# Graph attention over eight cores: the adjacency stored in the order of its loads

## The chip, the cores and the metric

One Trainium2 chip, all 8 of its cores, one program that each core runs on its own share of the rows. The metric is the time on the device of the slowest core, in microseconds (us).

## The reference, cut to what matters

One layer of graph attention over 8192 nodes with 128 features. The adjacency is a dense 8192 x 8192 matrix of int32 zeros and ones.

```python
Wh = h @ W_w.T
si = Wh @ a1
sj = Wh @ a2
e = si[:, None] + sj[None, :]
e = jnp.where(e >= 0, e, 0.2 * e)
alpha = softmax(jnp.where(adj == 0, -1e9, e), axis=1)
agg = alpha @ Wh
elu = jnp.where(agg > 0, agg, jnp.expm1(agg))
return layer_norm(h + elu, gamma, beta)
```

## The kernel before

Each core owns 1024 rows of the output. It walks over the 8192 columns in 64 tiles t of 128 nodes (the partitions). The host turns the columns for each core so that its own nodes come first, and stores the core's share of the adjacency transposed: a tile is 128 partitions (the nodes that are looked at) by 1024 int32 (the core's own rows), 512 KB.

For a tile three engines work in a row. VectorE makes the weights of the tile in one instruction (`weights`, L618): the larger of two exponentials, masked by the adjacency tile, with which it takes a minimum bit by bit. ScalarE scales the tile's 128 rows of x beforehand (`scale_tile`, L473). TensorE multiplies the 8 blocks of 128 weights with the scaled x (`product`, L302) and adds into eight sums in PSUM, 128 x 129 each. Each product stands as two records in the profile, so a tile has 16. VectorE also scores x: a group of four tiles of x at a time, shortly before those tiles are wanted (L566). The tiles are in three stages (0 to 15, 16 to 39, 40 to 63); at the start of a stage the maximum of the scores and the exponentials are renewed.

All loads are issued by SyncE, on one queue, in the order that `loads_of` writes out:

- x in 16 groups of four tiles (`load_x`, L232, 258 KB each). On the host each group is already one unbroken stretch of memory, 2064 bytes for each partition.
- Tiles 0 to 15 of the adjacency one by one (`load_one`, L236, 512 KB each), with the x groups between them.
- Tiles 16 to 51 in pairs (`load_adj`, L242, 1024 KB each). A pair waits, before it is issued, for VectorE to have used up the tiles that lay in its place (20 buffers).
- Tiles 52 to 63 in two spans each: first the columns of blocks 0 to 4 of all twelve (320 KB each), then those of blocks 5 to 7 (192 KB each), both by `load_end` (L251). VectorE makes their weights in the same order, so that the first five blocks can be finished while the rest are still at work.

In memory the adjacency is `adj_t`, of shape [32, 128, 2, 1024]: 32 pairs of tiles, in each pair 128 partitions, and for each partition the row of the even tile (4 KB) and behind it that of the odd tile. A pair is therefore one unbroken 1 MB. A single tile is 128 rows of 4 KB that lie 8 KB apart, and a span of an end tile is 128 rows of 2560 or 1536 bytes that lie 8 KB apart.

After the products follow, for four parts of the blocks (3, 2, 2 and 1), the copy out of PSUM, a transpose, the projection by W, the exponential and the layer norm (L480 to L700), and the stores (L261).

Of the kernel before, what the change touches and what calls it, by code (L numbers as in the profile page):

```python
# [7 lines left out]
I32 = mybir.dt.int32  # L8
# [6 lines left out]
P = 128  # L15
N = 8192
D = 128
ROWS = N // CORES
NT = N // P
# [5 lines left out]
OWN = ROWS // P  # L25
# [3 lines left out]
BUFS = 20  # L29
# [3 lines left out]
SPANS = [(0, 5), (5, OWN)]  # L33
AHEAD = 4
FIRST_PAIR = 16
# [10 lines left out]
def loads_of():  # L46

    order = [f"x{n}" for n in range(FIRST_GROUPS)] + ["a0", "tail"]
    for t in range(1, FIRST_PAIR):
        if t - 1 in X_AT:  # L50
            order.append(f"x{X_AT[t - 1]}")
        order.append(f"a{t}")
    for t in range(FIRST_PAIR, NT - ENDS, 2):
        for before in (t - 1, t):
            if before in X_AT:
                order.append(f"x{X_AT[before]}")
        order.append(f"a{t}")
    for c in range(len(SPANS)):
        order += [f"{'bc'[c]}{t}" for t in range(NT - ENDS, NT)]
    return order  # L60


PARTS = [(0, 3), (3, 5), (5, 7), (7, 8)]


# [5 lines left out]
def part_of(b):  # L71

    return next(k for k, (b0, b1) in enumerate(PARTS) if b < b1)


def gat_kernel(nc, x_flat, adj_t, a_and_w, w_t_and_rows, out):

    ctx = ExitStack()
    with ctx:  # L79
        def sb(name, shape, dt=F32):  # L80
            return ctx.enter_context(nc.sbuf_tensor(name, shape, dt))
# [4 lines left out]
        def sem(name):  # L86
            return ctx.enter_context(nc.semaphore(name))

        adj_sb = sb("adj_sb", [P, BUFS, ROWS], I32)
# [46 lines left out]

        turn_ps = [(p_one, p_one, p_two, p_one)[k][:, 0:512] for k in range(len(PARTS))]
        proj_ps = [(p_one, p_one, p_two, p_one)[k][:, 512:1024] for k in range(len(PARTS))]

# [6 lines left out]
        one_loaded = [sem(f'one_loaded{k}') for k in range(FIRST_PAIR)]  # L146
# [51 lines left out]
        def acc_of(b):  # L198

            k = part_of(b)  # L200
            n = b - PARTS[k][0]
            return acc[:, k, n * DB:(n + 1) * DB]

        def blocks_of(k, bank):

            count = PARTS[k][1] - PARTS[k][0]
            return bank[:, 0:count * D].rearrange("p (b k) -> p b k", k=D)
# [5 lines left out]
        def span(c):  # L213

            return slice(SPANS[c][0] * P, SPANS[c][1] * P)

        def end_sem(t, c):

            return (early_loaded, late_loaded)[c][t - (NT - ENDS)]
# [7 lines left out]
        @block.sync  # L227
        def _(sp):
            def load_x(n):
                first, count = GROUPS[n]  # L230
                rows = x_flat[first * P * DB:(first + count) * P * DB].rearrange("(p c) -> p c", p=P)
                sp.dma_start(x_sb[:, first:first + count, :].rearrange("p b k -> p (b k)"), rows).then_inc(  # L232
                    x_loaded[n], 16)

            def load_one(t):
                sp.dma_start(adj_sb[:, t, :], adj_t[t // 2, :, t % 2, :]).then_inc(one_loaded[t], 16)  # L236

            def load_adj(t):
                if t >= BUFS:

                    sp.wait_ge(e_ready, t + 1 - BUFS + 1)
                sp.dma_start(adj_sb[:, t % BUFS:t % BUFS + 2, :].rearrange("p a r -> p (a r)"),  # L242
                             adj_t[t // 2, :, :, :].rearrange("p a r -> p (a r)")).then_inc(
                    adj_loaded[t % BUFS // 2], 16)

            def load_end(t, c):

                if c == 0:

                    sp.wait_ge(e_ready, t - BUFS + 1)  # L250
                sp.dma_start(adj_sb[:, t % BUFS, span(c)], adj_t[t // 2, :, t % 2, span(c)]).then_inc(end_sem(t, c), 16)  # L251

            def load_tail():
                sp.dma_start(wgb_sb[:, :], w_t_and_rows).then_inc(tail_loaded, 16)  # L254

            def store(k):
                b0, b1 = PARTS[k]

                sp.wait_ge(out_ready, b1)
                rows = out[b0 * P:b1 * P, :].rearrange("(b p) k -> p b k", p=P)  # L260
                sp.dma_start(rows, work[:, b0:b1, :]).then_inc(out_stored, 16)  # L261

            sp.dma_start(aw_sb[:, :], a_and_w).then_inc(w_loaded, 16)
            for load in loads_of():
                if load == "tail":
                    load_tail()
                elif load[0] == "x":
                    load_x(int(load[1:]))
                elif load[0] in "bc":
                    load_end(int(load[1:]), "bc".index(load[0]))  # L270
                elif int(load[1:]) < FIRST_PAIR:
                    load_one(int(load[1:]))
                else:
                    load_adj(int(load[1:]))
            for k in range(len(PARTS)):
                store(k)

            sp.wait_ge(out_stored, 16 * len(PARTS))
# [503 lines left out]
def build_program(nc):  # L782

    def given(name, shape, dt=F32):
        return nc.dram_tensor(name, shape, dt, kind="ExternalInput").ap()

    x_flat = given("x_flat", [NT * P * DB])
    adj_t = given("adj_t", [NT // 2, P, 2, ROWS], I32)
    a_and_w = given("a_and_w", [D, 2 + D])
    w_t_and_rows = given("w_t_and_rows", [D, D + 2])  # L790
    out = nc.dram_tensor("out", [ROWS, D], F32, kind="ExternalOutput").ap()
    gat_kernel(nc, x_flat, adj_t, a_and_w, w_t_and_rows, out)


# [29 lines left out]
```

## Time and profile before

| | us |
|---|---|
| runs of the kernel before: median (lowest to highest) | 154.75 (154.08 to 156.09) |
| the profiled execution: its own time | 153.75 |
| the profiled execution: span of its slowest core (core 2) | 151.9 |
| spans of the eight cores | 150.9 to 151.9 |

The span goes from the first to the last instruction of a core; the time on the device is taken around it and was 1.85 us longer in this execution. TensorE's records cover 87% of the span and VectorE's 75%; the DMA engines are busy nearly without a break in the first 122 us. All rows below are of core 2 unless they say otherwise.

### The profile page before, as it was taken

What the parts mean: (1) busy time and instruction counts of PE and PEld (TensorE: products, weight loads), DVE (VectorE), ACT (ScalarE), POOL (GpSimd) and SP (SyncE); (2) the same over time, 40 slices, a digit from 0 to 9 for tenths busy, and PEclk for the clock granted to TensorE, in tenths of its full rate; (3) what the DMA queues carried; (4) which work ended last, traced back from release to release, by engine and by line L of the source; (5) the groups of instructions that cost most, each with busy time, mean ns of one, the idle gap of its engine ahead of it and who ended that gap; (6) DMA issues with size and microseconds to landing.
All of it is one profiled execution on the core that took longest, in us unless ns stands there. A gap on an engine that the chain in (4) does not pass through costs nothing.

```text
span 151.9 us, 2917 instructions; the slowest of 8 cores (150.9 to 151.9 us)
## 1 busy us (share of the span) xinstructions
PE 132.7 (87%) x1106; PEld 125.6 (83%) x1106; DVE 113.9 (75%) x296; ACT 39.1 (26%) x127; POOL 4.1 (3%) x12
## 2 busy tenths in 40 slices
PE   4969999949569987999999999999999999989800
PEld 2637898939469987999999999999999999979700
DVE  0598888677388865987886999987996997068283
ACT  3018900000017892000000025892000000270430
POOL 2000000000000000000000000000000000003011
PEclk9999999999999999999999999999999999999985
DMA  5889999999999999999999999999999940001101
GB/s 112 189 198 337 371 309 239 291 356 232 284 395 357 317 289 308 335 344 345 329 344 342 330 347 356 334 308 282 331 341 281 315 170 13 0 0 53 37 0 52
DMA packets 12046, 38.63 MB, mean 254 GB/s; under 512 B 1280, under 2 KB 4096, under 8 KB 9728
## 3 DMA queue, kind: packets, MB, share of 16 engines
q1 hardware_dynamic: 12032, 38.44, 79.9%
q8 instruction: 9, 0.15, 0.4%
q14 instruction: 5, 0.04, 0.1%
HBM read 37.91 MB, written 0.52 MB: 253 GB/s over the span
## 4 chain that ended last, share of the span: by engine, by line
PE 53%; DMA 30%; SPq 7%; DVE 3%; ACT 2%; issue 2%; POOL 0%; POOLq 0%; DVEq 0%
PE acc L302 52%; DMA adj_sb<-adj_t 30%; SPq L236 4%; SPq L232 3%; DVE wgt L618 1%; ACT work L495 1%; PE p_one L368 1%; ACT agg L501 1%; POOL rstd L768 0%; PE p_one L356 0%; POOLq L79 0%; PE p_two L368 0%; SPq L254 0%; DVE agg L665 0%; DVE stats L673 0%
## 5 line engine op out<-in xcount | busy, mean ns | idle before, releaser
L302 PE MATMUL acc<-x_sb,wgt 128*128 128x129 f32 x896 | 103.4, 276 | 6.2 <-DVE wgt L618 6.2
L302 PEld LDWEIGHTS acc<-x_sb,wgt 128*128 128x128 f32 x896 | 101.3, 192 | 7.8 <-DVE wgt L618 7.5
L618 DVE SCALAR_TENSOR_TENSOR wgt<-p_two,g_cols,adj_sb 128x1024 f32<-128x1024 f32 (+3 forms) x53 | 51.9, 1018 | 11.4 <-DMA adj_sb<-adj_t 10.8
L618 DVE SCALAR_TENSOR_TENSOR wgt<-p_one,g_cols,adj_sb 128x1024 f32<-128x1024 f32 x24 | 30.0, 1280 | 8.2 <-DMA adj_sb<-adj_t 7.0
L473 ACT ACTIVATE x_sb<-x_sb,q_cols 128x128 f32<-128x128 f32 x56 | 17.0, 418 | 0.1
L302 PE MATMUL acc<-own_scaled,wgt 128*128 128x129 f32 x128 | 15.6, 279 | 0.8 <-DVE wgt L618 0.6
L302 PEld LDWEIGHTS acc<-own_scaled,wgt 128*128 128x128 f32 x128 | 14.7, 192 | 1.9 <-DVE wgt L618 1.4
L439 ACT ACTIVATE g_cols<-gap 128x24 f32<-128x24 f32 (+1 forms) x3 | 0.6, 216 | 55.6 <-DVE gap L587 55.6
L566 DVE CUSTOM_DVE_ANT_0 junk<-x_sb,work 128x128 f32<-128x128 f32 x64 | 14.5, 287 | 0.3 <-DMA x_sb<-x_flat 0.3
L480 ACT COPY sums<-acc 128x258 f32<-128x258 f32 (+2 forms) x4 | 1.5, 376 | 31.9 <-PE acc L302 31.9
L290 PE MATMUL acc<-zeros 128*128 128x387 bf16 x24 | 6.6, 419 | 1.9 <-POOL zeros L776 1.9
L768 POOL TENSOR_TENSOR rstd<-var_eps,minus_half 128x2 f32<-128x2 f32 (+2 forms) x4 | 3.0, 739 | 144.7 <-DVE var_eps L684 144.7
L656 DVE SCALAR_TENSOR_TENSOR work<-work,x_sb 128x256 f32<-128x256 f32 (+2 forms) x4 | 1.7, 423 | 6.5 <-ACT work L495 6.5
L554 DVE CUSTOM_DVE_ANT_0 junk<-x_sb,work 128x128 f32<-128x128 f32 x8 | 1.9, 289 | 5.7 <-ACT work L505 5.7
L290 PEld LDWEIGHTS acc<-zeros 128*128 128x128 bf16 x24 | 2.8, 119 | 3.7 <-POOL zeros L776 1.9
L566 DVE DVE_READ_ACCUMULATOR2_ANT s_cols<- 128x1 f32 x64 | 5.3, 83 | 0.0
L467 ACT ACTIVATE acc<-acc,shrink 128x129 f32<-128x129 f32 x16 | 4.3, 359 | 2.1 <-PE acc L302 2.1
L432 ACT ACTIVATE p_two<-agg 128x512 f32<-128x512 f32 x4 | 2.4, 598 | 5.3 <-DVE agg L601 5.3
L297 PEld LDWEIGHTS p_one<-ident,si_cols 128*128 128x128 f32 x16 | 2.2, 212 | 1.3 <-DVE si_cols L554 1.3
L700 DVE SCALAR_TENSOR_TENSOR work<-work,rstd,wide_sb 128x128 f32<-128x128 f32 x8 | 2.5, 348 | 0.9 <-POOL rstd L768 0.8
L297 PE MATMUL p_one<-ident,si_cols 128*128 128x128 f32 x16 | 2.6, 307 | 0.2
L368 PE MATMUL p_one<-wgb_sb,num_t 128*128 128x128 f32 x12 | 2.0, 292 | 0.7 <-ACT num_t L487 0.7
(58 smaller groups left out, 45.3 us busy)
## 6 DMA issues: line engine op xcount, KB each, us to landing
adj_sb<-adj_t SPq DMA_DIRECT2D x18, 1024.0 KB, 26.8
adj_sb<-adj_t SPq DMA_DIRECT2D x16, 512.0 KB, 17.0
x_sb<-x_flat SPq DMA_DIRECT2D x16, 258.0 KB, 17.3
adj_sb<-adj_t SPq DMA_DIRECT2D x12, 320.0 KB, 20.7
adj_sb<-adj_t SPq DMA_DIRECT2D x12, 192.0 KB, 10.9
out<-work SPq DMA_DIRECT2D x2, 128.0 KB, 2.0
out<-work SPq DMA_DIRECT2D x1, 192.0 KB, 3.3
aw_sb<-a_and_w SPq DMA_DIRECT2D x1, 65.0 KB, 1.9
```

The source lines that it names most:

```text
L232: sp.dma_start(x_sb[:, first:first + count, :].rearrange("p b k -> p (b k)"), rows).then_inc(x_loaded[n], 16)
L236: sp.dma_start(adj_sb[:, t, :], adj_t[t // 2, :, t % 2, :]).then_inc(one_loaded[t], 16)
L290: nc.tensor.matmul(acc[:, n % BANKS, 0:3 * DB], zeros[:, 0:P], zeros[:, :], start=True, stop=True, skip_group_check=True)
L297: mm = nc.tensor.matmul(p_one[:, b * P:(b + 1) * P], si_cols[:, b:b + 1].broadcast_to([P, P]), ident[:, :], start=True, stop=True)
L302: return nc.tensor.matmul(acc_of(b), wgt[:, t % SLOTS, b * P:(b + 1) * P], table_of(t), start=False, stop=t == NT - 1, skip_group_check=True)
L368: mm = nc.tensor.matmul(blocks_of(k, proj_ps[k])[:, b - b0, :], num_t[:, b, :], wt_sb[:, :], start=True, stop=True)
L467: nc.scalar.activation(acc_of(b), acc_of(b), ACT.Copy, scale=shrink[:, s, b:b + 1]).then_inc(rescaled, 1)
L473: nc.scalar.activation(table_of(t)[:, 0:D], x_sb[:, t, 0:D], ACT.Copy, scale=q_cols[:, t:t + 1]).then_inc(scaled, 1)
L566: ins = nc.vector.tensor_tensor_reduce(junk[:, n % 2, k, :], x_sb[:, t, 0:D], v2_row, 1.0, 0.0, ALU.mult, ALU.add, s_cols[:, t:t + 1])
L618: return nc.vector.scalar_tensor_tensor(out=wgt[:, t % SLOTS, part], in0=(p_two, p_one)[s % 2][:, part], scalar=g_cols[:, t:t + 1], in1=ad ...
L700: nc.vector.scalar_tensor_tensor(out=work[:, b, :], in0=work[:, b, :], scalar=rstd[:, b:b + 1], in1=beta_sb[:, :], op0=ALU.mult, op1=ALU.a ...
L768: nc.gpsimd.tensor_tensor(rstd[:, b0:b1], var_eps[:, b0:b1], minus_half[:, b0:b1], ALU.pow).then_inc(rstd_ready, 1)
```

## The change

The adjacency is handed over as one flat array, `adj_flat`. `pieces_of` goes through the loads in their order and gives each its place: first element, tile, number of tiles, and first and last column. The host writes the pieces one behind the other in that order, each with the partitions outermost, and each load then reads its piece as 128 rows that lie directly behind one another. What is loaded, into which buffer, in which order and on which wait, stays as it was.

```diff
+def pieces_of():
+    pieces, first = {}, 0
+    for load in loads_of():
+        if load[0] not in "abc":
+            continue
+        t = int(load[1:])
+        c0, c1 = (0, OWN) if load[0] == "a" else SPANS["bc".index(load[0])]
+        count = 2 if load[0] == "a" and t >= FIRST_PAIR else 1
+        pieces[load] = (first, t, count, c0 * P, c1 * P)
+        first += P * count * (c1 - c0) * P
+    return pieces
...
+            pieces = pieces_of()
+
+            def piece(load):
+                first, t, count, c0, c1 = pieces[load]
+                return adj_flat[first:first + P * count * (c1 - c0)].rearrange("(p c) -> p c", p=P)
+
             def load_one(t):
-                sp.dma_start(adj_sb[:, t, :], adj_t[t // 2, :, t % 2, :]).then_inc(one_loaded[t], 16)
+                sp.dma_start(adj_sb[:, t, :], piece(f"a{t}")).then_inc(one_loaded[t], 16)
...
                 sp.dma_start(adj_sb[:, t % BUFS:t % BUFS + 2, :].rearrange("p a r -> p (a r)"),
-                             adj_t[t // 2, :, :, :].rearrange("p a r -> p (a r)")).then_inc(
+                             piece(f"a{t}")).then_inc(
                     adj_loaded[t % BUFS // 2], 16)
...
-                sp.dma_start(adj_sb[:, t % BUFS, span(c)], adj_t[t // 2, :, t % 2, span(c)]).then_inc(end_sem(t, c), 16)
+                sp.dma_start(adj_sb[:, t % BUFS, span(c)], piece(f"{'bc'[c]}{t}")).then_inc(end_sem(t, c), 16)
...
-    adj_t = given("adj_t", [NT // 2, P, 2, ROWS], I32)
+    adj_flat = given("adj_flat", [NT * P * ROWS], I32)
...
-        adj_t = rows.reshape(ROWS, NT // 2, 2, P).transpose(1, 3, 2, 0)
-        maps.append({"x_flat": x_flat, "adj_t": np.ascontiguousarray(adj_t), **shared})
+        adj_t = rows.reshape(ROWS, NT, P).transpose(2, 1, 0)
+        adj_flat = np.concatenate([adj_t[:, t:t + n, c0:c1].reshape(-1) for _, t, n, c0, c1 in pieces_of().values()])
+        maps.append({"x_flat": x_flat, "adj_flat": adj_flat, **shared})
```

## Rows read from the trace of the kernel before

**Rows 1.** The chain that ended last, in order of time: start, length, what.

```profile
27.32 1.65 SPq L242
...
30.02 24.68 DMA adj_sb<-adj_t
...
54.80 1.29 DVE wgt L618
...
56.13 31.36 PE acc L302 x272
...
87.71 42.21 PE acc L302 x376
...
135.70 6.03 PE acc L302 x54
```

**Rows 2.** The same chain on core 7.

```profile
43.54 24.99 DMA adj_sb<-adj_t
```

**Rows 3.** Waits of VectorE, 10 to 62 us: total, times, longest.

```profile
DVE wgt L618 <- DMA adj_sb<-adj_t: 11.3, 9, 2.3
```

**Rows 4.** The same, 62 to 131 us.

```profile
DVE wgt L618 <- DMA adj_sb<-adj_t: 8.2, 10, 1.3
```

**Rows 5.** Busy time by stretch: last two columns are the DMA engines' share and GB/s.

```profile
10.00:20.00 10.00, 9.38 (x72) 7.95 (x73) 9.28 (x35) 7.18 (x24) 0.00 (x0) 1.00 0.99 322
20.00:30.00 10.00, 8.72 (x74) 8.15 (x72) 7.24 (x23) 0.00 (x0) 0.00 (x0) 1.00 1.00 274
30.00:40.00 10.00, 7.24 (x63) 6.86 (x61) 5.84 (x23) 0.00 (x0) 0.00 (x0) 1.00 0.98 276
40.00:50.00 10.00, 7.87 (x67) 7.68 (x68) 8.06 (x13) 3.07 (x10) 0.00 (x0) 1.00 1.02 361
34.00:40.00 6.00, 5.11 (x46) 4.92 (x45) 3.65 (x20) 0.00 (x0) 0.00 (x0) 1.00 0.98 233
40.00:48.00 8.00, 5.87 (x50) 5.68 (x51) 6.34 (x10) 1.13 (x4) 0.00 (x0) 1.00 1.01 365
48.00:60.00 12.00, 11.29 (x98) 10.81 (x96) 8.70 (x19) 9.92 (x35) 0.00 (x0) 1.00 0.99 307
60.00:80.00 20.00, 20.00 (x175) 19.65 (x176) 16.83 (x44) 0.00 (x0) 0.00 (x0) 1.00 1.00 339
80.00:98.00 18.00, 18.00 (x162) 17.86 (x161) 16.91 (x28) 5.44 (x20) 0.00 (x0) 1.00 1.00 345
...
104.00:114.00 10.00, 10.00 (x92) 10.00 (x91) 8.71 (x10) 0.00 (x0) 0.00 (x0) 1.00 0.95 322
114.00:122.00 8.00, 8.00 (x74) 8.00 (x73) 5.56 (x7) 0.00 (x0) 0.00 (x0) 1.00 0.97 301
```

**Rows 6.** The stretch of 20 to 30 us on cores 0 and 7.

```profile
20.00:30.00 10.00, 8.33 (x70) 7.76 (x69) 7.08 (x23) 0.00 (x0) 0.00 (x0) 1.00 0.99 266
...
20.00:30.00 10.00, 9.06 (x79) 8.68 (x78) 7.43 (x24) 0.00 (x0) 0.00 (x0) 1.00 0.99 279
```

**Rows 7.** DMA view: packets by size; issues, KB each, median us to landing.

```profile
DMA packets 12046, 38.63 MB, mean 254 GB/s; under 512 B 1280, under 2 KB 4096, under 8 KB 9728
...
adj_sb<-adj_t SPq DMA_DIRECT2D x16, 512.0 KB, 18.0
```

**Rows 8.** Instructions on the adjacency buffers: ns min/median/max, first and last start.

```profile
L618 DVE SCALAR_TENSOR_TENSOR wgt<-p_two,g_cols,adj_sb x53: 609/1274/1285, 13.0 to 128.7; 128x1024 f32<-128x1024 f32 x27, 128x640 f32<-128x640 f32 x12, 128x384 f32<-128x384 f32 x12, 128x512 f32<-128x512 f32 x2
...
L242 SPq DMA_DIRECT2D adj_sb<-adj_t x18: 327/1952/6563, 27.3 to 79.7; - x18
L236 SPq DMA_DIRECT2D adj_sb<-adj_t x16: 432/814/3583, 3.1 to 25.9; - x16
```

**Rows 9.** A costliest group: busy us, mean ns of one, idle before and releaser.

```profile
L618 DVE SCALAR_TENSOR_TENSOR wgt<-p_one,g_cols,adj_sb 128x1024 f32<-128x1024 f32 x24 | 30.1, 1280 | 7.4 <-DMA adj_sb<-adj_t 6.6
```

**Rows 10.** VectorE in order of time, near the end of the weights.

```profile
121.22 8.05 DVE L618 SCALAR_TENSOR_TENSOR wgt<-p_two,g_cols,adj_sb 128x640 f32<-128x640 f32 x14 [1.05 <-DMA adj_sb<-adj_t]
```

More of the change, by code:

```diff
@@ L73, in part_of, with gat_kernel @@
     return next(k for k, (b0, b1) in enumerate(PARTS) if b < b1)
-def gat_kernel(nc, x_flat, adj_t, a_and_w, w_t_and_rows, out):
+def gat_kernel(nc, x_flat, adj_flat, a_and_w, w_t_and_rows, out):
     ctx = ExitStack()
@@ L791, in build_program @@
     out = nc.dram_tensor("out", [ROWS, D], F32, kind="ExternalOutput").ap()
-    gat_kernel(nc, x_flat, adj_t, a_and_w, w_t_and_rows, out)
+    gat_kernel(nc, x_flat, adj_flat, a_and_w, w_t_and_rows, out)
 def kernel(x, adj, L0_gnn_W_w, L0_gnn_a1, L0_gnn_a2, L0_gnn_gamma, L0_gnn_beta):
```

## The prediction

> **What bounds the kernel now.** I read the chain that ended last first [rows 1]. From 56.13 us to the end it is TensorE's products, one after another, with short steps between them; TensorE never stands still there for long. What stands ahead of 56.13 us is one instruction of VectorE that makes the weights of a tile, and ahead of that a load of the adjacency by the pair line, issued at 30.02 us and landed 24.68 us later, at 54.70. It is the second pair issued (the first went out at 27.32), so tiles 18 and 19. Core 7 has the same picture with a later pair, issued at 43.54 and landed 24.99 us after that, at 68.53 [rows 2]. So the span is two pieces: up to about 55 to 68 us the loads set the pace, and from there TensorE's own work does, with a length that no load changes. A load that lands d us earlier in the first piece brings the end d us forward, one for one, until something else is late.
>
> The waits say the same. VectorE waits 11.3 us for adjacency tiles between 10 and 62 us [rows 3]. It waits 8.2 us more later on [rows 4], but those waits are VectorE running ahead of TensorE: in the rows by stretch TensorE is busy in every microsecond from 60 to 122 us [rows 5].
>
> How much could come back at the most? TensorE's 376 records from 87.71 us took 42.21 us [rows 1], 0.112 us each, so a tile of 16 records is 1.80 us. Eighteen tiles (0 to 17) would take 32.4 us. They are done at 56.13 us and VectorE starts its first weights at 13.0 us [rows 8], so TensorE has some 43 us for them: 10.7 us of slack is the ceiling for any gain. VectorE would allow it as well: at 1.28 us a tile [rows 9] plus the scores it has 11.3 us idle in that time.
>
> **The rate of the loads, by stretch** [rows 5]. The last two columns are what to look at. The share of the 16 DMA engines is 0.98 to 1.02 throughout, so from 10 us on they are never short of work; yet they move 322, 274, 276 and 361 GB/s in the four stretches of 10 us up to 50, and 339 and 345 GB/s between 60 and 98 us. An engine that is busy and moves less has packets that take longer. In the first four stretches the loads in flight are the single tiles, 4 KB of each 8 KB (issued from 3.1 to 25.9 us, 18.0 us to landing at the median [rows 7, 8]), with x between them and the first pairs behind. From 60 to 98 us it is pairs, which lie unbroken, and the last x groups. The dips stand at the same place on other cores (266 and 279 GB/s from 20 to 30 us on cores 0 and 7, 274 on core 2 [rows 5, 6]), so they belong to what the program does at that time.
>
> **The change, part by part.**
>
> Pairs: nothing changes. A pair was an unbroken 1 MB before, and since tiles 0 to 15 still take up the first 8 MB, pairs even keep their places in the array. x is not touched.
>
> Number and size of packets: unchanged, I take it. A packet goes into one partition. The proof is in the count: of 12046 packets all but 9728 have 8 KB or more, that is 2318, and 18 pairs times 128 partitions are 2304 [rows 7]. The rows of a pair do lie directly behind one another in memory and are still moved one by one. So a single tile stays 128 packets of 4 KB, an end span 128 of 2560 or 1536 bytes.
>
> SyncE's issues: same number, same two-level pattern (128 rows, then one run) on both sides. They cost 0.43 us when the queue has room, and the longer ones (median 0.81, up to 3.58 us [rows 8]) are the queue being full. Nothing to add.
>
> The 16 single tiles: this is the only part on the path. Their rows move from 8 KB apart to 4 KB apart, and all that can differ is how well the memory serves that. The trace shows no unbroken load with 4 KB rows, so I bound it by the nearest rows. In the 40 us from 10 to 50 the core moved 3.22 + 2.74 + 2.76 + 3.61 = 12.33 MB. If the memory served it as it serves pairs between 60 and 98 us (339 and 345 GB/s, 342 by length), it would take 12.33 / 0.342 = 36.1 us: a gain of 3.9 us. If it served it as the first unbroken loads right behind, 307 GB/s from 48 to 60 us, it would take 40.2 us: no gain. The first is nearest in the state of the kernel (a full queue, loads long under way), the second in time and in mix (pairs and x). I see no reason for either alone and take the middle rate, 324.5 GB/s: 38.0 us, a gain of 2.0 us. Below nothing is possible too (the third rival).
>
> The 24 end spans: also unbroken now. They move at 322 and 301 GB/s [rows 5], 6 to 12% under the pairs, so they may gain 1 to 2 us of their some 20. It costs or gives nothing: VectorE ends the last weights at 121.22 + 8.05 = 129.27 us [rows 10], and TensorE starts the 54 records that hold most of their products at 135.70 [rows 1], 6.4 us later. Those 6.4 us are the cover; were the spans slower by that much, it would be gone.
>
> Where the gain stops: with the pair of tiles 18 and 19 2.0 us earlier, the pairs behind it on the same queue follow, since the queue is full and stays in order, so on core 7 too the late pair moves. The next thing that could be late is the rate from 48 to 60 us: a pair of tiles at 307 GB/s takes 1.05 / 0.307 = 3.4 us and TensorE needs 3.6 for it, so with an x group (0.26 MB, 0.86 us) between two pairs the loads are still a little behind TensorE there, as they are now. It neither adds nor takes.
>
> Sum against the profiled execution: 153.75 - 2.0 = 151.75 us. The three runs have a median of 154.75, which is 1.0 us above that execution, and I forecast against the median: 154.75 - 2.0 = 152.8 us.
>
> One sentence of the Trainium skill bears on the place where I chose. "DMA: Bandwidth & Descriptors", section "Latency and other measured facts", gives copies with large power-of-two row pitches, 207 GB/s at a pitch of 512 KiB against a full rate of 214, and far less only at 2 MiB and more, and advises unbroken tiles. An estimate from that page for a stage of 40 us would be 40 x 7 / 214 = 1.3 us at most, since the pitch here is 8 KB: 153.5 us. No row here shows another pitch of the same load.
>
> **The rivals.**
>
> *Nothing happens* (154.75 us, and with noise 154 to 156). The dips come from many cores starting on small packets at once, not from gaps between rows. For it: 40 to 48 us still has single tiles landing (the last was issued at 25.9 us) and runs at 365 GB/s, the best of all; unbroken loads have their dip too, 307 GB/s from 48 to 60 us; and the end spans, with gaps of 5.5 KB and more, still reach 322 [rows 5]. This is also the case in which the change does not do what it says, since a load is cut by partitions whatever lies between its rows. The Trainium skill has this as a rule against the change ("DMA: Bandwidth & Descriptors", section "Rules for kernel authors": the tile's shape in SBUF decides the descriptors when the program is built); the trace agrees with it in the count of packets above.
>
> *The full gain* (150.85 us). The gaps are the cause of every dip, and the first stage runs at 342 GB/s: minus 3.9 us. At the rate of the best stretch, 365 GB/s, it would be 12.33 / 0.365 = 33.8 us, minus 6.2, 148.55. For it: the two stretches in which single tiles make up most of the traffic, 274 from 20 to 30 and 233 from 34 to 40 us, are the lowest of the kernel, and from 60 to 98 us, with nothing but unbroken loads, there is none of that. Against it: the 365 just after.
>
> *Slower* (159.75 us). The 16 DMA engines take each its own partitions, so with 4 KB rows their places in memory move to half the distance, and a load covers 512 KB where it was strewn over 1 MB. If several engines then meet in the same part of the memory, the whole first stage runs like its bad stretch, 274 GB/s: 12.33 / 0.274 = 45.0 us, plus 5.0. It decides at once, as there is no cover on this path; it is over 2% from a rate under 12.33 / 43.1 = 286 GB/s. Against it: x groups, unbroken with rows of only 2064 bytes, are in flight in the good stretches as in the bad ones.
>
> **How the numbers follow.** Part of the gain (about 1 to 3 us) 0.38, nothing (within 1 us) 0.32, the full gain or more 0.22, slower 0.08. The likeliest gives 152.8. Two per cent is 3.1 us, about what a measurement of this kernel can tell from no change, as its three runs lie 2 us apart; below 151.65 are the full gain and the upper end of the part: 0.30. Slower by over 2%: 0.07. The range takes in nothing with its noise (156.2) and the full gain with a little of the best rate (150.0); the best rate itself and the slower case stay out.
>
> **What would show it.** Right: from 10 to 40 us the DMA engines move over 300 GB/s at the same share, no stretch of 6 us is near 233, the pair of tiles 18 and 19 lands at about 52.7 us, VectorE waits 2 us less before 62 us, and TensorE's work from that pair to the end is as long as before; packets as many and of the same sizes. Wrong: the dips stay where they are, in the same width (nothing); or they go and the pair still lands at 54 us, since the engines that fall behind are what counts and not the mean; or the pairs from 48 to 68 us run slower, and take back what the single tiles gave.

## The result and the profile after

The changed kernel takes 148.94 us (median of 4 runs, 148.13 to 149.19) against 154.62 us before (4 runs): a ratio of 0.961, 95% interval 0.953 to 0.969. That is 5.7 us less; 2.0 us were forecast, with a range down to 150.0. The spans of the cores, which lay between 150.9 and 151.9 us, lie between 145.6 and 147.4 us. (In the changed kernel the lines are some 20 higher: products L322, weights L638.)

The busy time by stretch of core 2, in the columns of [rows 5]:

```profile
10.00:20.00 10.00, 9.38 (x72) 7.95 (x73) 9.28 (x35) 7.19 (x24) 0.00 (x0) 1.00 1.00 324
20.00:30.00 10.00, 9.94 (x89) 9.75 (x88) 8.34 (x25) 0.00 (x0) 0.00 (x0) 1.00 1.00 331
30.00:40.00 10.00, 9.93 (x85) 9.42 (x85) 9.45 (x26) 0.94 (x3) 0.00 (x0) 1.00 1.02 346
40.00:50.00 10.00, 8.88 (x77) 8.49 (x75) 7.34 (x17) 8.11 (x29) 0.00 (x0) 1.00 1.02 310
34.00:40.00 6.00, 5.93 (x54) 5.74 (x53) 5.48 (x10) 0.94 (x3) 0.00 (x0) 1.00 1.01 341
...
48.00:60.00 12.00, 10.67 (x91) 10.11 (x91) 9.03 (x22) 4.00 (x14) 0.00 (x0) 1.00 0.98 328
60.00:80.00 20.00, 19.89 (x176) 19.52 (x175) 15.90 (x34) 0.00 (x0) 0.00 (x0) 1.00 1.00 339
80.00:98.00 18.00, 18.00 (x161) 17.85 (x161) 16.74 (x23) 10.60 (x37) 0.00 (x0) 1.00 1.01 342
```

The two stretches of 274 and 276 GB/s [rows 5] are now 331 and 346, and the hole of 233 from 34 to 40 us is 341. The DMA engines' share is as before. TensorE, which was busy for 8.72 and 7.24 of the 10 us, is busy for 9.94 and 9.93. From 60 us on the rates are what they were, 339 and 342 GB/s. The best stretch of before, 361 from 40 to 50 us, has become 310: it now holds pairs and x alone.

The chain that ended last on core 2 (start, length, what), beside [rows 1]:

```profile
38.09 26.20 DMA adj_sb<-adj_flat
...
65.73 16.60 PE acc L322 x144
...
82.55 42.21 PE acc L322 x376
...
130.54 6.03 PE acc L322 x54
```

On this core the load that is last is now a later pair, landed at 64.29 us, and from there TensorE's work is as long as before: 42.21 us for the 376 records, and the 54 records near the end 6.03 us, 5.2 us earlier than in [rows 1].

What TensorE waited before its products on core 2 (the costliest groups: busy, mean ns of one, idle before and releaser), in the kernel before and then in the changed one:

```profile
L302 PE MATMUL acc<-x_sb,wgt 128*128 128x129 f32 x896 | 103.3, 276 | 5.6 <-DVE wgt L618 5.6
...
L302 PE MATMUL acc<-own_scaled,wgt 128*128 128x129 f32 x128 | 15.8, 279 | 1.6 <-DVE wgt L618 1.5
```

```profile
L322 PE MATMUL acc<-x_sb,wgt 128*128 128x129 f32 x896 | 103.8, 276 | 1.8 <-DVE wgt L638 1.7
...
L322 PE MATMUL acc<-own_scaled,wgt 128*128 128x129 f32 x128 | 15.2, 278 | 0.4 <-DVE wgt L638 0.2
```

The two groups lost 5.0 us of waiting, and the span of this core fell by 5.0 us, from 151.9 to 146.9. So on this core the gain is all TensorE's waiting for tiles. VectorE's own wait for tiles between 10 and 62 us fell from 11.3 us [rows 3] to 6.5: by 4.8 us, where 2 were forecast.

Packets and landing, beside [rows 7]:

```profile
DMA packets 12046, 38.63 MB, mean 262 GB/s; under 512 B 1280, under 2 KB 4096, under 8 KB 9728
...
adj_sb<-adj_flat SPq DMA_DIRECT2D x16, 512.0 KB, 15.1
```

Not a packet more or less, and none of another size. A single tile lands 15.1 us after its issue where it took 18.0.

One more thing is in the trace. Each load is carried by 16 DMA engines, and each reports when its part has landed; VectorE can only start after the last. For tile 15, the last single one, and for the pair of tiles 18 and 19, mean over the eight cores, in us, worked out from the times of these reports in the two traces:

```
                        first engine   ninth engine   last engine   last - ninth
before, tile 15             38.62          42.59         46.64          4.1
after,  tile 15             37.18          38.64         40.27          1.6
before, tiles 18 and 19     45.53          48.56         53.53          5.0
after,  tiles 18 and 19     44.37          45.88         47.96          2.1
```

In the middle of the field the pair lands 2.7 us earlier. Its last part lands 5.6 us earlier, since the lag of the last engine behind the middle has shrunk from 5.0 to 2.1 us.

### The profile page after: what moved, and what is told of

It reads as the page before. It is cut to its first block, busy times and chain, and to the rows that moved or that the text cites. A ratio compares the mean times of both kernels' runs of the same rounds, so it can differ in the third digit from the quotient of the medians.

```text
span 147.4 us, 2917 instructions; the slowest of 8 cores (145.6 to 147.4 us)
## 1 busy us (share of the span) xinstructions
PE 132.9 (90%) x1106; PEld 125.9 (85%) x1106; DVE 113.7 (77%) x296; ACT 39.0 (26%) x127; POOL 4.1 (3%) x12
## 4 chain that ended last, share of the span: by engine, by line
PE 43%; DMA 30%; SPq 14%; DVE 5%; issue 3%; ACT 2%; POOL 0%; POOLq 0%; DVEq 0%
PE acc L322 41%; DMA adj_sb<-adj_flat 30%; SPq L246 7%; SPq L256 6%; DVE wgt L638 3%; ACT work L515 1%; PE p_one L388 1%; ACT agg L521 1%; POOL rstd L788 0%; PE p_one L376 0%; POOLq L93 0%; SPq L262 0%; PE p_two L388 0%; SPq L274 0%; DVE agg L685 0%
## 5 line engine op out<-in xcount | busy, mean ns | idle before, releaser
L322 PE MATMUL acc<-x_sb,wgt 128*128 128x129 f32 x896 | 104.1, 276 | 2.3 <-DVE wgt L638 2.3
L322 PEld LDWEIGHTS acc<-x_sb,wgt 128*128 128x128 f32 x896 | 101.5, 192 | 4.4 <-DVE wgt L638 4.0
L638 DVE SCALAR_TENSOR_TENSOR wgt<-p_two,g_cols,adj_sb 128x1024 f32<-128x1024 f32 (+3 forms) x53 | 51.8, 1018 | 5.1 <-DMA adj_sb<-adj_flat 3.9
L638 DVE SCALAR_TENSOR_TENSOR wgt<-p_one,g_cols,adj_sb 128x1024 f32<-128x1024 f32 x24 | 30.0, 1280 | 10.6 <-DMA adj_sb<-adj_flat 9.8
L322 PEld LDWEIGHTS acc<-own_scaled,wgt 128*128 128x128 f32 x128 | 14.5, 192 | 0.9 <-ACT own_scaled L493 0.5
L322 PE MATMUL acc<-own_scaled,wgt 128*128 128x129 f32 x128 | 15.0, 276 | 0.3 <-DVE wgt L638 0.2
## 6 DMA issues: line engine op xcount, KB each, us to landing
adj_sb<-adj_flat SPq DMA_DIRECT2D x16, 512.0 KB, 15.1
```

What stands on the lines that cost most here:

```text
L322: return nc.tensor.matmul(acc_of(b), wgt[:, t % SLOTS, b * P:(b + 1) * P], table_of(t), start=False, stop=t == NT - 1, skip_group_check=True)
L638: return nc.vector.scalar_tensor_tensor(out=wgt[:, t % SLOTS, part], in0=(p_two, p_one)[s % 2][:, part], scalar=g_cols[:, t:t + 1], in1=ad ...
```

## The experiments

**Which part of the change.** The first run keeps the old places for the end spans, the second for the single tiles.

```diff
-  piece(f"{'bc'[c]}{t}")                        # first run: end spans as before
+  adj_old[t // 2, :, t % 2, span(c)]
...
-  sp.dma_start(adj_sb[:, t, :], piece(f"a{t}"))  # second run: single tiles as before
+  sp.dma_start(adj_sb[:, t, :], adj_old[t // 2, :, t % 2, :])
```

Single tiles alone:

> Tiles 0 to 15 are read unbroken as in the change; the 24 end spans are read as before, as rows 8 KB apart. Theory (the whole gain is the first 16 tiles, and the end spans are covered): 149 us, as the changed kernel, ratio to the kernel before 0.955 to 0.97; from 20 to 40 us 330 GB/s and more; the end spans land some us later than in the changed kernel and nobody waits. Rival (the gain of 6 us is over the 3.9 us that I had for the first stage because the end spans give the rest): 151 us, ratio 0.975 to 0.985.

Measured: 149.98 us, ratio 0.962 (0.955 to 0.968). Core 2 from 20 to 30 us and from 34 to 40 us:

```profile
20.00:30.00 10.00, 10.00 (x92) 10.00 (x91) 9.05 (x26) 0.00 (x0) 0.00 (x0) 1.00 0.99 322
34.00:40.00 6.00, 5.55 (x50) 5.36 (x49) 5.25 (x7) 0.94 (x3) 0.00 (x0) 1.00 1.01 340
```

End spans alone:

> The other half of the change: tiles 0 to 15 are read as before, 4 KB out of every 8 KB; the end spans are read unbroken. Theory (the end spans are covered): 154.6 us, ratio 0.99 to 1.01, with the dips to 230 to 275 GB/s between 20 and 40 us back. Rival (the end spans give some 2 us): 152.5 us, ratio 0.98 to 0.99.

Measured: 155.46 us, ratio 0.998 (0.995 to 1.002). The same two stretches on core 3, its slowest:

```profile
20.00:30.00 10.00, 8.93 (x75) 8.36 (x74) 7.45 (x27) 0.00 (x0) 0.00 (x0) 1.00 0.98 263
...
34.00:40.00 6.00, 5.12 (x46) 4.93 (x45) 3.88 (x20) 0.00 (x0) 0.00 (x0) 1.00 0.97 247
```

The single tiles are the whole gain; the end spans are worth nothing that can be measured.

**Is it the gaps?** The single tiles get places of their own in memory, with G tiles to a row, so that the rows of a tile lie G times 4 KB apart: three for 12 KB, four for 16 KB. All else is the changed kernel.

```diff
-  sp.dma_start(adj_sb[:, t, :], piece(f"a{t}"))
+  sp.dma_start(adj_sb[:, t, :], adj_ones[t // G, :, t % G, :])
```

> As the changed kernel, but tiles 0 to 15 are stored three to a row, so that a tile is 128 rows of 4 KB that lie 12 KB apart: gaps of 8 KB, larger than before, and a tile strewn over 1.5 MB. Theory A (what hurt was the distance of 8 KB, an even number of 4 KB rows: all rows of a tile fall on the same half of places, and with 12 KB they alternate): about 149 us, ratio 0.955 to 0.975, no stretch under 300 GB/s between 20 and 40 us. Theory B (what hurts is any gap: memory serves best what is unbroken): no better than before, 154 to 157 us, ratio 0.99 to 1.02, dips to 230 to 275 GB/s.

Measured: 149.31 us, ratio 0.955 (0.948 to 0.963). The gaps are twice as large as in the kernel before and the gain is all there. Theory B falls: memory need not be read unbroken.

> As the changed kernel, but tiles 0 to 15 are stored four to a row: rows of 4 KB that lie 16 KB apart. Theory A (rows at an even multiple of 4 KB fall on the same part of places, now a quarter): clearly worse than before, 158 to 170 us, ratio 1.02 to 1.10, dips under 230 GB/s. Theory B (any gap costs, and about the same): as before, 153 to 157 us, ratio 0.99 to 1.02.

Measured: 155.35 us, ratio 0.997 (0.993 to 1.001). As before, which is theory B's number and not theory A's. With 12 KB harmless and 16 KB as bad as 8 KB, neither stood as it was written.

**The same gaps, other places.** Two tiles share 1 MB as in the kernel before, but an even tile has the lower 4 KB in even partitions and the upper 4 KB in odd ones.

```diff
-  sp.dma_start(adj_sb[:, t, :], piece(f"a{t}"))
+  sp.dma_start(adj_sb[:, t, :], (adj_ones[t // 2, :, 0:4:3, :], adj_ones[t // 2, :, 1:3, :])[t % 2])
```

> As the kernel before for tiles 0 to 15 in all but one thing: two tiles share 1 MB, 8 KB to a partition, but an even tile has the lower half in even partitions and the upper half in odd ones, an odd tile the reverse. The same number of gaps, the same 1 MB for two tiles, and every row still alone between rows of another tile or beside one of its own. Theory A (both halves in every load): as the changed kernel, 149 us, ratio 0.955 to 0.97, no stretch under 290 GB/s from 20 to 40 us. Theory B (gaps cost): near the kernel before, 153 to 156 us, ratio 0.985 to 1.01.

Measured: 149.63 us, ratio 0.960 (0.954 to 0.966). The full gain. What matters is which places a load's rows take, not that there is something between them.

**All rows in the same half.** Each tile has 1 MB of its own (rows 8 KB apart) or 2 MB (rows 16 KB apart), always with the first 4 KB of each row; a third run has rows 8 KB apart in 2 MB.

```diff
-  sp.dma_start(adj_sb[:, t, :], piece(f"a{t}"))
+  sp.dma_start(adj_sb[:, t, :], adj_ones[t, :, 0, :])      # third run: adj_ones[t, 0, :, 0, :]
```

> As the changed kernel, but each of tiles 0 to 15 has a 1 MB of its own, its rows 8 KB apart, all of them in the lower 4 KB of their 8 KB. In the kernel before, even tiles lay in the lower and odd tiles in the upper half. Theory A (a load whose rows all lie in the same half meets itself, and the loads in the other half that were in flight beside it gave relief): worse than the kernel before, since that relief is gone: 160 to 172 us, ratio 1.03 to 1.10, under 250 GB/s on the whole from 10 to 40 us. Theory C (a pitch of 8 or 16 KB is bad in itself, whichever half): as before, 154 to 157 us, ratio 0.99 to 1.02.

Measured: 158.62 us, ratio 1.019 (1.011 to 1.027). Worse than before, as theory A alone has it, though short of its 160 to 172, and from 10 to 40 us the loads run at 275 GB/s (shown below) and not under 250.

> The same with rows 16 KB apart, all in the first quarter of their 16 KB. Theory A with only the step of 4 KB counting (16 KB was no worse than 8 KB before): as with 8 KB in the same half. Rival (each further doubling halves the places again, and in the earlier run with 16 KB the four kinds of loads side by side hid it): clearly worse than with 8 KB in the same half, by 5 us and more. Theory C: as before, 154 to 157 us.

Measured: 151.72 us, ratio 0.974 (0.969 to 0.979). None of the theories named beforehand allows this: it is better than the kernel before, and far better than with rows 8 KB apart. Two stretches show how. From 8 to 10 us the first tile is nearly alone in flight; from 10 to 40 us several loads are. The kernel before on core 2:

```profile
8.00:10.00 2.00, 0.82 (x5) 0.29 (x3) 2.00 (x20) 0.46 (x1) 0.00 (x0) 1.00 0.96 160
10.00:40.00 30.00, 25.34 (x203) 22.96 (x203) 22.36 (x79) 7.18 (x24) 0.00 (x0) 1.00 0.99 291
```

Halves in turn, on its slowest core:

```profile
8.00:10.00 2.00, 1.41 (x10) 0.74 (x9) 2.00 (x20) 0.58 (x1) 0.00 (x0) 1.00 0.97 302
10.00:40.00 30.00, 28.58 (x239) 26.77 (x240) 27.05 (x85) 7.83 (x27) 0.00 (x0) 1.00 1.00 328
```

Same half, 8 KB apart, 1 MB to a tile, on its slowest core:

```profile
8.00:10.00 2.00, 1.00 (x7) 0.39 (x4) 2.00 (x20) 0.59 (x1) 0.00 (x0) 1.00 1.00 168
10.00:40.00 30.00, 23.89 (x185) 21.14 (x185) 21.31 (x70) 7.30 (x24) 0.00 (x0) 1.00 0.98 275
```

Same half, 16 KB apart, 2 MB to a tile, on its slowest core:

```profile
8.00:10.00 2.00, 1.21 (x9) 0.54 (x7) 2.00 (x20) 0.58 (x1) 0.00 (x0) 1.00 0.98 180
10.00:40.00 30.00, 27.73 (x224) 25.38 (x225) 25.41 (x81) 7.52 (x26) 0.00 (x0) 1.00 0.99 317
```

With one load in flight the last is as bad as the others, 180 GB/s against 302. With several it runs at 317. So several loads of this form disturb one another far less than those 8 KB apart (275), although all of them take only the first 4 KB of their rows: something in how the loads lie to one another counts too.

**Loads by themselves.** To see the places without the kernel around them, the next program only loads, stage after stage; each form of it was run once.

```python
rows = mem[base:base + P * pitch].rearrange("(p c) -> p c", p=P)[:, 0:1024]
sp.dma_start(buf[:, i, :], rows).then_inc(done[k], 16)     # 8 loads a stage
...
sp.wait_ge(done[k], 16 * len(loads))
```

> Leaves out the whole computation (the output is a copy of loaded integers): loads alone, on all 8 cores at once. Fifteen stages one after another, each with 8 loads of 512 KB (128 rows of 4 KB), the next stage only when the last has landed. Places: 1 unbroken; 2 rows 8 KB apart, two loads to 1 MB (as in the kernel before); 3 rows 8 KB apart, each load in its own 1 MB; 4 rows 16 KB apart, four loads to 2 MB; 5 rows 16 KB apart, each in its own 2 MB; 6 rows 12 KB apart, three to 1.5 MB; then the same load eight times over: 7 unbroken, 8 rows 8 KB apart, 9 the same with the two halves in turn from load to load, 10 rows 16 KB apart, 11 32 KB, 12 12 KB, 13 8 KB with the halves in turn from partition to partition; 14 four unbroken loads of 1 MB; 15 as 1. Theory A (rows at a step of 8 KB or of its multiples all fall on one half of the places, and loads in flight beside it relieve this only where they fall on the other): stages 8, 10 and 11 at 150 to 200 GB/s, stages 1, 6, 7, 12, 13, 14, 15 at 300 and more, 2, 4 and 9 between them, 3 below 2. Theory C (any pitch of a power of two beyond the row is bad by itself): 2, 3, 4, 5, 8, 9, 10 and 11 alike. Rival (the dips need the rest of the kernel, its x loads or its engines): no stage differs from another by more than 10%.

Stages 7 to 15 on core 6, by stretch (the last two columns are again the engines' share and GB/s):

```profile
105.50:117.00 11.50, 0.00 (x0) 1.00 0.94 365
118.90:143.40 24.50, 0.00 (x0) 1.00 0.87 171
144.70:158.40 13.70, 0.00 (x0) 1.00 0.87 306
159.80:182.90 23.10, 0.00 (x0) 1.00 0.92 182
184.10:196.50 12.40, 0.00 (x0) 1.00 0.92 338
197.80:210.00 12.20, 0.00 (x0) 1.00 0.95 344
211.80:225.50 13.70, 0.00 (x0) 1.00 0.87 306
226.80:240.20 13.40, 0.00 (x0) 1.00 0.85 311
241.80:254.10 12.30, 0.00 (x0) 1.00 0.95 341
```

The same load over and over runs at 365 GB/s when it is unbroken, at 171 with rows 8 KB apart and at 182 with 16 KB: half. (Over all eight cores, counted from a stage's first packet to its last landing, it is 281 to 351 unbroken, 168 to 188 with 8 KB and 180 to 200 with 16 KB.) With 12 KB it is 344. With 8 KB and the two halves in turn, from load to load or from partition to partition, it is 306. That is theory A; theory C falls, and so does the rival that needs the rest of the kernel. One number is against theory A: 32 KB, 338 GB/s and not 150 to 200. The first six stages (240 to 293 GB/s here) differ too little to tell them apart; the first and the sixth, for which 300 and more were expected, ran at 280 and 291. And one form did not show the loss: two loads with rows 8 KB apart, one of them 4 KB behind the other, as in the kernel before, ran at 306 (stage 9) when repeated in turn, little under the unbroken stages 14 and 15 (311 and 341). What the repeated load shows is the same-half effect at its strongest, not the size of it in the kernel.

> The same program on one core, the other seven idle (the output has the same shape; the computation is left out). Rival D (the two halves are short only because two cores share a memory and walk through it in step): all stages within 5% of one another, at 380 GB/s or more. Theory A as it stands (one core's 16 DMA engines are enough to crowd the half): stages 8, 10 and 11 clearly below stage 7 here too, by 20% or more.

On one core, stages 7 to 11:

```profile
83.00:95.20 12.20, 0.00 (x0) 1.00 0.92 342
96.60:111.60 15.00, 0.00 (x0) 1.00 0.82 278
112.90:125.00 12.10, 0.00 (x0) 1.00 0.92 347
126.40:139.90 13.50, 0.00 (x0) 1.00 0.93 311
141.20:152.40 11.20, 0.00 (x0) 1.00 0.97 375
```

With 8 KB it is 278 against 342, 19% less, and with 16 KB 311, 9% less. Both are smaller losses than on eight cores (half), so most of the damage, though not all, needs the other cores. Neither expectation was met whole: not all stages are alike, and the drop is under 20% and absent with 32 KB (375). By the Trainium skill ("HBM Reference", section "Specifications (TRN2)") two cores share one memory. The runs agree as far as they go: one core alone gets 278 GB/s out of places that give each of eight cores 171.

What distinguishes 32 KB is that 128 such rows reach over 4 MB, and rows at 16 KB over 2 MB. The last two runs put that to the test.

> The computation is left out again; all 8 cores load alone, 8 loads a stage of 128 rows of 4 KB. Stages 1, 2, 15: unbroken. 3 to 8: rows 8 KB apart, the loads in turn from place 0 and from 4 KB, 1, 2, 4, 8 and 16 MB further on. 9, 10, 11: the same load eight times, rows 8 KB apart, at 2 KB, 0 and 4 KB. 12: rows 16 KB apart, in turn from 0 and 2 MB. 13, 14: the same load, rows 64 and 128 KB apart. Theory A2 (memory has two halves; which one a 4 KB row falls on goes by the 4 KB step together with the 2 MB step of its place, so that a load strewn over less than 2 MB at 8 or 16 KB meets itself, and one strewn over 4 MB at 32 KB does not): 3, 5 and 12 near 300 GB/s; 4, 6, 7, 8, 10 and 11 at 170 to 200; 9, 13 and 14 at 300 and more. Rival (any second place relieves, only the same rows over and over are slow): 3 to 8 all near 300. Rival (steps other than 2 MB decide): another one of 4, 6, 7, 8 is near 300 and 5 is not.

Stages 3 to 14 on core 0:

```profile
36.30:52.10 15.80, 0.00 (x0) 1.00 0.87 265
54.00:80.00 26.00, 0.00 (x0) 1.00 0.83 161
81.80:96.00 14.20, 0.00 (x0) 1.00 0.90 295
97.90:122.00 24.10, 0.00 (x0) 1.00 0.97 174
123.30:145.70 22.40, 0.00 (x0) 1.00 0.97 187
147.10:169.40 22.30, 0.00 (x0) 1.00 0.90 188
171.30:195.50 24.20, 0.00 (x0) 1.00 0.86 173
196.90:217.90 21.00, 0.00 (x0) 1.00 0.99 200
...
245.10:258.70 13.60, 0.00 (x0) 1.00 0.92 308
260.70:273.30 12.60, 0.00 (x0) 1.00 0.91 333
274.70:287.80 13.10, 0.00 (x0) 1.00 0.87 320
```

A second load 4 KB further on relieves (265 GB/s), and so does one 2 MB further on (295). One at 1, 4, 8 or 16 MB does not (161, 174, 187, 188). With rows 16 KB apart, in turn from two places 2 MB apart, it is 308. Rows 64 and 128 KB apart, which reach over 8 and 16 MB, run at 333 and 320, as fast as the unbroken loads of the last stage (330). One expectation was missed: rows that start at 2 KB and so lie across the middle of their 8 KB run at 173, and not at 300. So it is not two halves with a border at 4 KB. It looks rather as if the parallel places of the memory repeat every 8 KB and a row of 4 KB covers half of them wherever it begins, with a shift by half at every 2 MB. That picture is inferred from the rates; the runs show the rates, and only for distances within one array.

> As the run with rows 8 KB apart in the same half, except that each tile has 2 MB of its own and not 1 MB. Theory A2: even tiles fall on one half and odd tiles on the other, as in the kernel before or a little better, and far better than in 1 MB: 151 to 155 us, ratio 0.97 to 1.0. Theory A without the 2 MB step: as in 1 MB, 158.6 us, ratio 1.02.

Measured: 151.18 us, ratio 0.972 (0.967 to 0.977), against 1.019 with 1 MB to a tile. Nothing but the distance between the tiles differs between the two. The picture is not whole, though: by it the kernel before, whose neighbouring tiles lie 4 KB apart, should be relieved as these tiles 2 MB apart are, and it took 155.33 us beside this run.

**A further step.** One more run loads tiles 16 to 51 one by one as well (VectorE then waits for each of them by itself).

```diff
-FIRST_PAIR = 16
+FIRST_PAIR = 52
...
+                if t >= BUFS:
+                    sp.wait_ge(e_ready, t - BUFS + 1)
+                sp.dma_start(adj_sb[:, t % BUFS, :], piece(f"a{t}")).then_inc(one_loaded[t % BUFS], 16)
```

> As the changed kernel, but tiles 16 to 51 too are loaded one by one, unbroken, each as soon as its own buffer is free. Theory (after the change TensorE waits some 3 us more, for pairs between 45 and 72 us; a tile that need not wait for its partner lands some 1.5 us earlier): 147 to 148 us, ratio 0.945 to 0.96. Rival (the loads run at some 335 GB/s with rows of 4 KB as of 8 KB, and what is wanted last is bound by that): as the changed kernel, 149 us, ratio 0.955 to 0.965.

Measured: 149.39 us, ratio 0.957 (0.947 to 0.967). The interval overlaps that of the change (0.953 to 0.969), so it cannot be told from it; no kernel was found that clearly beats the changed one.

## Why the prediction was wrong

**What bounds it, and the ceiling.** Held. TensorE's work after the last late load kept its length, and every microsecond that left its waits left the span (5.0 and 5.0 us on core 2). The gain stayed under the ceiling of 10.7 us.

**Packets, issues, pairs, x, end spans.** Held: the packets are the same to the last one, and the end spans by themselves gave a ratio of 0.998. Their cover was there: in the kernel with old end spans TensorE's products waited for weights after 98 us on one core alone, and for 0.2 us (core 3, whose chain that ended last goes through an end span), and the ratio did not differ (0.962 and 0.961).

**The rate of the first stage.** Held in size, and that was luck: it was the middle of two values between which I had no reason to choose. I took 324.5 GB/s for 10 to 50 us; the four stretches after are 324, 331, 346 and 310, in the mean 328. By my own sum that is 12.33 / 0.328 = 37.6 us, a gain of 2.4 us where I had 2.0. The reason that I gave against the gaps as the cause fell: 365 GB/s from 40 to 48 us did not mean that gaps are harmless. By the sizes of the packets in the trace of before, single tiles made up only 17 to 33% of the bytes that the eight cores moved then, and pairs 56 to 68%; from 34 to 40 us, at 233 GB/s on core 2, single tiles made up 88 to 94%.

**From the rate to the landing: this step failed.** I wrote that a load that lands d us earlier brings the end d us forward, and took d from the mean rate, with "the pair of tiles 18 and 19 2.0 us earlier". A mean rate moves the middle of the 16 engines: the ninth landed the pair 2.7 us earlier. The load has landed when the last engine has, and that one came 5.6 us earlier, since its lag fell from 5.0 to 2.1 us. Those 2.9 us are the missing part: 2.7 + 2.9 = 5.6, against 5.0 us of the cores' mean span (151.5 to 146.5) and 5.7 us of the metric. (A later pair, tiles 26 and 27, came 5.4 us earlier.) The other kept traces go the same way. For tiles 18 and 19 the lag is 4.6 us with the old single tiles, 4.5 with 16 KB and 4.5 with 8 KB in the same half, none of which gained; it is 1.7 us with single tiles alone and 1.8 with the halves in turn, which have the whole gain. With 16 KB in the same half it is 1.6 us as well, but the ninth engine landed the pair at 48.5 us, as late as before: that run has the smaller lag without the earlier middle. Its last engine came 3.4 us earlier (50.1 us), and the run gained 4.0 us. The lag was there to be read in the trace of before, 5 us on this very load. I named it only as a thing that might spoil the gain, and not as a term that could shrink.

**The 1.3 us from the row pitches.** The Trainium skill ("DMA: Bandwidth & Descriptors", section "Latency and other measured facts") gives 207 GB/s at a pitch of 512 KiB against a full rate of 214, and I inferred that a pitch of 8 KB must cost less. It cost 5.7 us here and not 1.3 at most. A repeated load with 4 KB rows on eight cores loses half its rate at 8 and 16 KB (171 and 182 GB/s), and runs at 338 at 32 KB and at 333 and 320 at 64 and 128 KB. The measurement decides: on these rows the cost does not rise with the pitch. That rows in step meet in the same part of the memory, which the Trainium skill gives in that section as an inference, agrees with these rates.

**The rivals.** "Nothing happens" was wrong although the packets are unchanged, as it expected; the run with 12 KB, which has the same packets and larger gaps, lost the dips. Its best point, the 365 GB/s, was mostly pairs. "The full gain" had the cause right, the gaps in the first stage, but as it turned out the size of the step and not the gap; and its 3.9 us came from the same mean. That its other figure, 148.55 us by the rate of 365 GB/s, lies near the measured time is luck, since the first stage ran at 328. "Slower" did not come; its thought, that engines meet in the same part of the memory, fits the kernel before better than the changed one.

**Left open.** Why the holes stand at just 20 to 30 and 34 to 40 us was not shown: from 10 to 20 us single tiles made up 80% of core 2's bytes too, and it moved 322 GB/s. Why an engine falls behind, which ones do, and whether always the same, was not shown either: the traces tell when the 16 reports come, not whose they are. Why the two halves in turn from load to load, the form of the kernel before, cost 5.7 us there while tiles 2 MB apart cost less, is open, and with it the size of the effect in the kernel. Unbroken loads ran at 280 GB/s in the first stage of the program of loads on core 6 and at 341 for the same loads in its last, a difference that does not show on one core (351 and 354); its cause is open.

## What to carry to other kernels

When a load is strided, look at its step beside its row: rows that lie at twice or four times their length, 4 KB here, can lower the rate while the DMA engines look fully busy (274 GB/s at a share of 1.00 here, and half the rate where one load was repeated); a step of three times, or the two halves in turn from row to row, cured it here as well as an unbroken layout. Rate and share tell of the mean engine; a wait ends with the last, so read how far the last engine's part lands behind the middle, and count that lag as a term of its own. When a change moves the rate, ask what it does to that lag.

## What the runs showed of the hardware

The rate of a load of 128 rows of 4 KB on eight cores goes by the places of its rows: 171 GB/s with a step of 8 KB and 182 with 16 KB when the same load is repeated, 338 to 365 with 4, 12 and 32 KB (core 6). Two loads with 8 KB steps relieve each other at a distance of 4 KB or 2 MB (265 and 295, core 0), and not at 1, 4, 8 or 16 MB (161 to 188). One core alone loses far less to the same step (278 against 342 GB/s). In the kernel the last of a load's 16 parts landed 5.0 us behind the ninth with the single tiles 8 KB apart, and 2.1 us with them unbroken (tiles 18 and 19, mean of eight cores).
